# A two-stage graph network on one core: the fixed instruction orders at both ends are laid out anew, and GpSimd scales the last graph's probabilities

### What does this kernel compute?

```python
h = relu(layernorm(x))
for l in range(2):                                   # layers 0 and 1 of the graph network
    u = select_by_triangle(h @ (h @ W_left.T).T, h @ (h @ W_right.T).T, adj) / sqrt(384)
    e = exp(u) * adj
    att = e / (e.sum(2) + 1e-10)
    h = relu(layer_norm(att @ (h @ W_lin.T + b_lin)) * a + b)
x = x + h
c = relu(layernorm(x))
q, k, v = c @ Wq.T, c @ Wk.T, c @ Wv.T + bv          # 12 heads of 32
scores = q @ k.T * 384 ** -0.5 + 2 * adj
p = softmax(scores), rows of zeros alone give 0
out = x + (p @ v) @ Wo.T + bo
```

### What does the change do?

Only tables change. All `_FIRST` and `_LAST` lists are ordered anew. The loop ends one graph earlier, and the `_LAST` lists begin one graph earlier in return, so that the last four graphs are drained in straight-line code. The transfers of the first weights stand ahead of the vectors and the residual. In the last graph, `SC` leaves ScalarE's list and stands in GpSimd's, whose code for it was in the kernel before and in no list. Filler products go from 95 to 57 in the first lists and from 72 to 22 in the last. The loop's lists and the banks stay.

```diff
 WARM_FIRST = {
-    0: (0, 10), 2: (0, 36), 9: (0, 19), 11: (1, 10), 13: (1, 4), 22: (1, 5), 34: (4, 3), 62: (3, 8),
+    0: (0, 12), 2: (0, 8), 9: (0, 15), 11: (1, 13), 13: (1, 4), 22: (1, 5),
 }
 WARM_LAST = {
-    22: (0, 5), 57: (4, 5), 60: (4, 7), 64: (4, 7), 68: (2, 7), 74: (4, 4), 81: (6, 2), 85: (6, 4), 88: (5, 8),
-    91: (4, 7), 98: (4, 10), 102: (4, 3), 111: (0, 3),
+    119: (4, 9), 125: (6, 5), 129: (3, 5), 169: (7, 3),
 }
...
 SCALAR_FIRST = (
-    (0, "W", 0), (0, "W", 1), (0, "T", 0, 0), (0, "T", 0, 1), (0, "W", 2), (0, "G", 0, 0), (0, "W", 3), (0, "W", 4),
-    (0, "G", 0, 1), (0, "W", 5), (0, "G", 0, 2), (0, "HH", 0, 0), (0, "W", 6), (0, "W", 7), (0, "E", 0, 0),
+    (0, "W", 0), (0, "W", 1), (0, "T", 0, 0), (0, "T", 0, 1), (0, "G", 0, 0), (0, "W", 2), (0, "G", 0, 1),
+    (0, "G", 0, 2), (0, "W", 3), (0, "HH", 0, 0), (0, "HH", 0, 1), (0, "W", 4), (0, "E", 0, 0), (0, "EH", 0, 0),
...
 SCALAR_LAST = (
...
-    (2, "O", 1), (2, "P", 11), (1, "QK", 1), (2, "O", 2), (1, "EX", 0), (1, "EX", 1), (1, "SC", 0), (1, "EX", 2),
-    (1, "SC", 1), (1, "QK", 2), (1, "EX", 3), (1, "P", 0), (1, "SC", 2), (1, "SC", 3), (1, "EX", 4), (1, "P", 1),
...
+    (2, "O", 1), (2, "P", 10), (2, "P", 11), (2, "O", 2), (1, "QK", 1), (1, "EX", 0), (1, "EX", 1), (1, "EX", 2),
+    (1, "QK", 2), (1, "EX", 3), (1, "P", 0), (1, "P", 1), (1, "EX", 4), (1, "P", 2), (1, "EX", 5), (1, "P", 3),
...
 GPSIMD_LAST = (
...
-    (1, "EL", 1, 0), (1, "EL", 1, 1), (1, "X", 1, 0), (1, "X", 1, 1), (1, "CLp"), (1, "ACC"),
...
+    (1, "EL", 1, 1), (1, "X", 1, 0), (1, "X", 1, 1), (1, "CLp"), (1, "SC", 0), (1, "SC", 1), (1, "SC", 2),
+    (1, "SC", 3), (1, "SC", 4), (1, "SC", 5), (1, "SC", 6), (1, "SC", 7), (1, "SC", 8), (1, "SC", 9), (1, "SC", 10),
+    (1, "SC", 11), (1, "ACC"),
 )
 SYNC_FIRST = (
-    (0, "ldx"), (0, "VEC"), (0, "W", 0), (0, "ldres"), (0, "W", 1), (0, "W", 2), (0, "W", 3), (0, "ldat"),
-    (0, "ldan"), (0, "W", 4), (0, "W", 5), (1, "ldx"), (0, "ldac"), (0, "W", 6), (0, "W", 7), (1, "ldan"),
+    (0, "ldx"), (0, "W", 0), (0, "W", 1), (0, "W", 2), (0, "ldan"), (0, "ldat"), (0, "VEC"), (0, "W", 3),
+    (0, "W", 4), (1, "ldan"), (0, "ldres"), (0, "W", 5), (1, "ldx"), (0, "W", 6), (0, "W", 7), (0, "ldac"),
...
-LOOP_BEGIN, LOOP_END = 4, GRAPHS - 0
+LOOP_BEGIN, LOOP_END = 4, GRAPHS - 1
```

More of the change, by code:

```diff
@@ L102 @@
     (1, "T", 0, 1), (1, "G", 0, 0), (0, "X", 1, 0), (0, "X", 1, 1), (1, "G", 0, 1), (1, "G", 0, 2), (1, "H", 0, 0),
[8 rows of a table removed]
[8 rows of a table added]
     (0, "P", 8), (1, "QK", 1), (2, "X", 0, 0), (2, "X", 0, 1), (0, "P", 9), (0, "P", 10), (0, "P", 11), (1, "V", 0),
[4 rows of a table removed]
[4 rows of a table added]
 )
 TENSOR_LAST = (
[15 rows of a table removed]
[23 rows of a table added]
 )
 SCALAR_FIRST = (
[19 rows of a table removed]
[19 rows of a table added]
 )
 SCALAR_LAST = (
[19 rows of a table removed]
[27 rows of a table added]
 )
 VECTOR_FIRST = (
[25 rows of a table removed]
[25 rows of a table added]
 )
 VECTOR_LAST = (
[24 rows of a table removed]
[36 rows of a table added]
 )
 GPSIMD_FIRST = (
[2 rows of a table removed]
[2 rows of a table added]
     (0, "E", 1, 1), (0, "EL", 1, 0), (0, "EL", 1, 1), (0, "X", 1, 0), (0, "X", 1, 1), (1, "MASK"), (0, "CLp"),
[2 rows of a table removed]
[2 rows of a table added]
     (1, "EL", 1, 0), (1, "EL", 1, 1), (1, "X", 1, 0), (1, "X", 1, 1), (1, "CLp"), (2, "MASK"), (2, "E", 0, 0),
[2 rows of a table removed]
[2 rows of a table added]
 )
 GPSIMD_LAST = (
[4 rows of a table removed]
[9 rows of a table added]
 )
 SYNC_FIRST = (
-    (0, "ldx"), (0, "VEC"), (0, "W", 0), (0, "ldres"), (0, "W", 1), (0, "W", 2), (0, "W", 3), (0, "ldat"),
-    (0, "ldan"), (0, "W", 4), (0, "W", 5), (1, "ldx"), (0, "ldac"), (0, "W", 6), (0, "W", 7), (1, "ldan"),
-    (0, "W", 8), (0, "W", 9), (1, "ldat"), (2, "ldx"), (0, "stack", 0), (1, "ldres"), (0, "stack", 1), (2, "ldat"),
-    (0, "stack", 2), (2, "ldan"), (1, "stack", 0), (3, "ldan"), (1, "ldac"), (3, "ldx"), (1, "stack", 1),
-    (0, "store"), (2, "ldres"), (1, "stack", 2),
+    (0, "ldx"), (0, "W", 0), (0, "W", 1), (0, "W", 2), (0, "ldan"), (0, "ldat"), (0, "VEC"), (0, "W", 3),
+    (0, "W", 4), (1, "ldan"), (0, "ldres"), (0, "W", 5), (1, "ldx"), (0, "W", 6), (0, "W", 7), (0, "ldac"),
+    (0, "W", 8), (0, "W", 9), (1, "ldat"), (2, "ldx"), (0, "stack", 0), (1, "ldres"), (0, "stack", 1),
+    (0, "stack", 2), (2, "ldan"), (2, "ldat"), (3, "ldx"), (3, "ldan"), (1, "ldac"), (1, "stack", 0), (0, "store"),
+    (1, "stack", 1), (2, "ldres"), (1, "stack", 2),
 )
 SYNC_LAST = (
-    (1, "ldat"), (2, "ldac"), (2, "stack", 0), (2, "stack", 1), (3, "store"), (1, "ldres"), (2, "stack", 2),
-    (1, "stack", 0), (1, "ldac"), (1, "stack", 1), (2, "store"), (1, "stack", 2), (1, "store"),
+    (2, "ldat"), (1, "ldan"), (1, "ldx"), (3, "ldac"), (3, "stack", 0), (3, "stack", 1), (4, "store"), (2, "ldres"),
+    (1, "ldat"), (3, "stack", 2), (2, "stack", 0), (2, "ldac"), (3, "store"), (2, "stack", 1), (1, "ldres"),
+    (2, "stack", 2), (1, "ldac"), (1, "stack", 0), (1, "stack", 1), (1, "stack", 2), (2, "store"), (1, "store"),
 )
```

### What does the profiler show before the change?

One profiled execution on the slowest core, in us unless ns is written; L12 is line 12 of the kernel. 1 busy time (PEld: TensorE's weight loads), 2 busy tenths in 40 slices (PEclk: granted clock), 3 DMA queues, 4 the chain that ended last, 5 costly groups with the idle time before them and its releaser, 6 DMA issues.

```text
span 1859.2 us, 48174 instructions
## 1 busy us (share of the span) xinstructions
PE 1832.0 (99%) x14158; PEld 1740.5 (94%) x14158; DVE 1631.7 (88%) x5290; ACT 1323.5 (71%) x3755; POOL 561.6 (30%) x841
## 2 busy tenths in 40 slices
PE   8999999999999999999999999999999999999987
PEld 8999999999999999999999999999999999999985
DVE  5788899999899999899999899999899999899875
ACT  4286776777777777777787777787677787677776
POOL 2323332333332333232333222333222333223210
PEclk9999999999999999999999999999999999999999
DMA  6122332222332222332222332222332222332221
GB/s 210 62 82 81 111 106 72 90 91 82 110 110 73 88 88 82 110 110 73 91 84 82 110 110 73 93 82 82 110 110 73 93 82 82 110 110 76 77 71 62
DMA packets 146006, 171.56 MB, mean 92 GB/s; under 512 B 9392, under 2 KB 132272, under 8 KB 145840
## 3 DMA queue, kind: packets, MB, share of 16 engines
q1 hardware_dynamic: 145968, 171.09, 27.8%
HBM read 57.80 MB, written 12.58 MB: 38 GB/s over the span
## 4 chain that ended last, share of the span: by engine, by line
PE 92%; DVE 3%; ACT 2%; issue 1%; DMA 1%; POOL 0%; SPq 0%; DVEq 0%; ACTq 0%
PE ps_bank L948 63%; PE ps_bank L1077 9%; PE ps_bank L1034 7%; PE ps_bank L1089 5%; PE ps_bank L1067 5%; PE ps_bank L992 2%; PE ps_bank L1041 1%; DMA prob_t<-in_w 1%; ACT prob L705 1%; ACT prob L714 1%; DVE neg_t L897 0%; ACT prob_t L725 0%; PE ps_bank L977 0%; DVE att L850 0%; DVE g_lo L832 0%
## 5 line engine op out<-in xcount | busy, mean ns | idle before, releaser
L714 ACT ACTIVATE prob<-prob,row_scale 128x256 f32<-128x256 f32 x768 | 343.9, 503 | 152.9 <-DVE row_scale L918 152.9
L705 ACT ACTIVATE prob<-neg_t,neg_max 128x256 f32<-128x256 f32 x768 | 382.8, 503 | 66.6 <-PE ps_bank L1077 38.8
L897 DVE CUSTOM_DVE_ANT_0 neg_t<-ps_bank,adj_c 128x256 f32<-128x256 f32 x768 | 292.3, 418 | 61.6 <-PE ps_bank L1067 45.2
L725 ACT ACTIVATE prob_t<-ps_bank 128x512 f32<-128x512 f32 x384 | 224.6, 596 | 92.2 <-PE ps_bank L1077 83.8
L905 DVE TENSOR_REDUCE any_t<-neg_t 128x2 f32<-128x512 f32 x384 | 258.4, 674 | 0.1
L1077 PE MATMUL ps_bank<-ident,prob 128*128 128x128 f32 x1536 | 216.5, 273 | 9.2 <-ACT prob L714 5.7
L608 POOL TENSOR_TENSOR h_lin_lo<-h_lin,h_lin_hi 128x384 fp32r<-128x384 f32 x128 | 122.2, 955 | 248.3 <-ACT h_lin_hi L678 248.3
L1077 PEld LDWEIGHTS ps_bank<-ident,prob 128*128 128x128 f32 x1536 | 178.6, 141 | 18.7 <-issue 7.2
L665 ACT ACTIVATE g_hi<-ps_bank 128x512 fp32r<-128x512 f32 x192 | 114.1, 594 | 99.6 <-PE ps_bank L948 99.6
L948 PE MATMUL ps_bank<-hT_hi,w_hi_left 128*128 128x256 f32 x576 | 167.4, 291 | 1.3 <-DVE hT_lo L759 1.0
L948 PE MATMUL ps_bank<-hT_hi,w_lo_left 128*128 128x256 f32 x576 | 161.1, 280 | 0.0
(11 more groups left out here) (126 smaller groups left out, 5766.7 us busy)
## 6 DMA issues: line engine op xcount, KB each, us to landing
qk_stack<-qk_parts SPq DMA_DIRECT2D x384, 256.0 KB, 2.6
x_in<-in_x SPq DMA_DIRECT2D x32, 384.0 KB, 3.1
x<-in_x SPq DMA_DIRECT2D x32, 384.0 KB, 3.1
out<-acc SPq DMA_DIRECT2D x32, 384.0 KB, 2.5
adj_tr<-in_adj_t SPq DMA_DIRECT2D x32, 256.0 KB, 2.7
adj_n<-in_adj SPq DMA_DIRECT2D x32, 256.0 KB, 2.9
adj_c<-in_adj SPq DMA_DIRECT2D x32, 256.0 KB, 2.8
weight_room<-in_w SPq DMA_DIRECT2D x4, 576.0 KB, 5.1
```

Source lines behind the costliest of these rows:

```text
L705: ins = act.activation(prob[:, k % PROB_BUFS, i, :], neg_t[:, k % 2, i, :], ACT.Exp, bias=neg_max[:, col:col + 1], scale=-1.0, accum_out=r ...
L714: ins = act.activation(prob[:, k % PROB_BUFS, i, :], prob[:, k % PROB_BUFS, i, :], ACT.Copy, scale=row_scale[:, col:col + 1])
L725: act.activation(prob_t[:, :, 2 * pr:2 * pr + 2, qb * P:(qb + 1) * P], banks[BANK[step]][:, :].rearrange("p (a b m) -> p a b m", a=NB, b=2 ...
L897: ins = dve.tensor_tensor_reduce(neg_t[:, k % 2, i, :], banks[BANK[step]][:, i * NODES:(i + 1) * NODES], adj_c[:, qb, :], -2.0, BIG, ALU.a ...
```

### How long did it take before?

| | before |
|---|---|
| timed | 1863.51 us |
| profiled execution | 1860.95 us, span 1859.2 us |
| TensorE busy | 1832.0 us (99%) |
| VectorE busy | 1631.7 us (88%) |
| ScalarE busy | 1323.5 us (71%) |
| GpSimd busy | 561.6 us (30%) |
| chain that ended last | TensorE 92%, VectorE 3%, ScalarE 2%, DMA 1% |

### What did the forecast say?

The prediction saw gains only at the ends, bound by weight transfers while filling and by ScalarE while draining: 1863.5 - 7 (filling) - 8 (drain: 7 scaling, 1 filler) = 1848.5 us. It forecast 1848 us, range 1837 to 1858 us.

### What happened to the run time?

New time over old: 0.9875, so faster.

The changed kernel took 1839.34 us (median of 4 runs, 1839.17 to 1839.63) against 1862.39 us for the kernel before (4 runs, of which the 1863.51 us above are the first 3): a ratio of 0.9875 (95% interval 0.9858 to 0.9892), 23 us less. The profiled execution took 1839.17 us, its span is 1837.5 us.

What follows compares the result with a forecast made beforehand.

Steps and rivals of the forecast that it cites:

- the loop stays as it was: Between the program's ends: TensorE is busy without gaps and the loop's tables are untouched, so no change was expected there.
- The filling: Start of the program, where the chain of waits goes through the weight transfers: a gain of about 7 us.
- the transfers by themselves: Filling: vectors and residual, 1.97 MB, go behind the second weight, which was to save 5.4 us.
- conversions of weights: Filling: ScalarE no longer converts weights 5 to 7 before the first graph's exponentials, given 2 us.
- The last graph's scaling: Drain: 24 scalings, 12.1 us, leave ScalarE for GpSimd; 7 of the 12 us counted as gain.
- ScalarE set the end: Last 40 us: ScalarE's rows set the end, busy 17.62 of 20 us while TensorE ran dry.
- isn't a new limit: Drain: 24 scalings on GpSimd at 0.732 us need about 17.6 us beside ScalarE, so GpSimd would not limit.
- The rest of the drain: Drain: the shorter filler lies mostly in idle time, so it gains 1 us more.
- The way to the other side: Both ends: with 88 fewer filler products TensorE's granted clock falls, time about 1880 us; slower was given 0.06.

### Why was the prediction right, and where its steps were not?

The time fell from 1862.4 to 1839.3 us, 23 us; 15 were forecast. The main cause is that the lists of the engines were fitted to each other anew at both ends. Single moves inside the old lists gave nothing: the new order of the first transfers alone 0.8 us, GpSimd's scaling alone 1.0 us the wrong way, both within the measurement's uncertainty. With the last graph's scaling and ScalarE's order of that graph put back, all the other new lists still gave 14.5 us (1847.3 us). The two together add 8 us: scaling on GpSimd 4.5 us (1842.8 us), and the order of ScalarE's steps that feeds it 3.5 us more.

- **That the loop stays as it was** held: 55.65 us a graph in both kernels, and the same 1446.9 us from graph 1 to graph 27.

- **The filling, forecast at 7 us, measured 7.4**, and 7 to 10 over profiles with the same first lists. That the size came out is partly luck, for the reason was only half of it. I had given 5.4 us to the transfers by themselves, from the bytes ahead of the second weight, and 2 us to conversions of weights that ScalarE no longer makes before the first graph's exponentials. The weight came 3.9 us earlier (its conversion started at 8.56 instead of 12.50 us), but by itself that gave nothing. First the 36 filler products, a fixed number, kept TensorE until 17.5 us. With 8 instead of 36, ScalarE's old list held the first graph behind conversions of weights that land at 18.6 and 21.9 us, so that its output came only 0.7 us earlier. The first graph's first exponential tells it best: it started at 30.2 us in the kernel before, 30.7 with the new transfers alone, 28.7 with them and the short filler, 29.6 with all new lists but the old transfers (some 1.5 us of that are products at the lower granted clock, after TensorE had stood idle for 5.7 us), and 24.0 in the changed kernel. Transfers and order of steps are one change there, and the gain needs both; whether the long filler alone would hold up the new lists wasn't tried. That I had counted the transfers as a gain of their own, and called the conversions a matter of 2 us, is the step that failed.

- **The last graph's scaling, forecast at 7 of ScalarE's 12.1 us, measured 7.0** between the last two outputs (37.5 to 30.5 us). This agreement is luck too: the 7.0 us contain the new order of ScalarE's steps, which the forecast doesn't have, and the move alone gave nothing in the old lists. That ScalarE set the end was right. In the kernel before, its exponentials, scalings and evictions made up 46% of the chain of waits from graph 30's output on, and TensorE, busy 15.08 of the 20 us that the forecast looked at, did not run dry there. But the step that GpSimd "isn't a new limit" was wrong. I had sized a scaling by GpSimd's multiplication of two tiles of that shape, 0.732 us; it took 0.923 us, 22.1 us for 24 instead of 17.6, and GpSimd now sets the pace. From 1816.0 us it scales twelve times without a pause, 10.87 us, and its scaling is 32% of the chain from graph 30's output on. TensorE waits 6.1 us for it, as it had waited 5.7 us for ScalarE's. The Trainium skill, in "GPSIMD Engine Reference", section "Engine selection", calls one-input operations on GpSimd roughly line-rate and two-input ones about twice as slow as VectorE's. Here the one-input scaling by a column was slower than the two-input multiplication, and VectorE's two operations with two columns on 128x384 numbers, more data, took 0.474 and 0.771 us (L856 and L845 of the changed kernel), so the measurement decides against "line-rate". The gain also needs the lists. The time from the last graph's first exponential to its last eviction of transposed probabilities was, in us:

| lists of the last graph | ScalarE scales | GpSimd scales |
|---|---|---|
| old | 33.6 | 36.1 |
| new, ScalarE's steps in their old order | 34.0 | 31.2 |
| all new | not tried | 27.2 |

  The entry of 33.6 us was 33.9 and 34.9 us in two other runs with the same last lists, so differences of 1 us say nothing here. In the old lists evictions 1 to 3 stand ahead of exponential 5, so ScalarE waits for GpSimd, and GpSimd then waits for the exponentials: 8.5 us of waits between its scalings, 5.3 with the other engines' new lists, 1.6 when ScalarE's exponentials run ahead too.

- **The rest of the drain, forecast at 1 us for shorter filler, measured 7.4 us** (1.0, 4.4 and 2.0 us in the three graphs before the last). This is the term that was mis-sized, and its ground was wrong: taking all end filler out of the old lists made them 4 us slower. What the forecast left out is that TensorE's own products could be moved. The old lists let 59.0 us pass between the outputs of graphs 28 and 29, more than a loop turn, with TensorE busy for 58.5 of them; the new ones take 54.6, with 20 fewer of its own matmul records there and 34 more in the next stretch, where TensorE had gaps. From graph 27's output to the end the time that TensorE did not spend on own products fell from about 37.7 to 21.3 us. With no filler at the end the old lists still needed 59.2 us there (1707.38 to 1766.53 us), so filler isn't it. Which engine's list does it, and what the extra straight-line graph adds, no run separates.

- **The way to the other side, a lower clock after less filler**, is real and small here. Taking all end filler from the old lists cost 4 us. The granted clock of the last 20 us fell to 0.59, with a stretch of ten at 0.50, the lower of its two levels, after TensorE had been busy 10.8 of the 20 us before it. The changed kernel has 22 filler products where there were 72 and kept 0.86 to 0.91 in its last 37 us.

### What carries over to other kernels?

When every engine runs a fixed list, a saving on one of them is worth only what the lists of the others let through: an earlier transfer or a relieved engine moved nothing until fillers, conversions and evictions that stood ahead of the now ready work were moved as well. Before such a change is sized, look for what stands next in the in-order lists of the other engines at that time; filler of a fixed count is one of those things. Look also for stretches where the main engine is full next to stretches where it has gaps: here, by the counts of the trace, its own work moved from one to the other, and the drain got shorter. And price an operation on GpSimd by that operation, not by its nearest relative.

### What did the runs show of the hardware?

- GpSimd's scaling of 128x256 numbers by a column took 0.923 us, its multiplication of two tiles of that shape 0.734; ScalarE's scaling 0.503.
- The granted clock matters at the very end: the last sixteen small products of the attention took 1.94 us in the kernel before, at a granted clock of 0.50, and 1.07 us in the changed one, at 1.00. The Trainium skill, in "TensorE: Matmul & The Clock Gate", section "The HAM clock gate", says that the gate has been seen at half and at full rate only. Stretches of 0.50 and of 1.00 agree; values between are means over stretches that hold both, as the 0.74 of the kernel before from its last eviction of transposed probabilities on.
- The transfers of the first 20 us are near their limit: 351 GB/s from 10 to 20 us in the run with the new transfers and short filler, the DMA engines 98% busy. A request that is moved ahead there should push another behind; that is inferred from the 98%.
